# Gathers of a graph layer's mask stage in two column halves of the TensorE array

**Trace summary.** One profiled execution on the slowest core, in us unless ns is written; L12 is line 12 of the kernel. 1 busy time (PEld: TensorE's weight loads), 2 busy tenths in 40 slices (PEclk: granted clock), 3 DMA queues, 4 the chain that ended last, 5 costly groups with the idle time before them and its releaser, 6 DMA issues. The chain is left out here.

```text
span 4063.8 us, 258198 instructions
## 1 busy us (share of the span) xinstructions
PE 3726.6 (92%) x99855; PEld 3570.8 (88%) x99856; DVE 3323.0 (82%) x5561; ACT 2293.6 (56%) x5432; POOL 2420.1 (60%) x4693
## 2 busy tenths in 40 slices
PE   4888758888879999999998999999998999999998
PEld 4777658888859999899997999999997999989998
DVE  7999968888867888788877888878886788878887
ACT  4988858888841111388881111168884111138887
POOL 2667723333325666577774666667775566657776
PEclk8888879999989999999999999999999999999999
DMA  1000169999937777677754777767773777767775
GB/s 36 15 15 14 16 211 333 342 338 335 336 114 234 241 243 249 194 190 190 190 160 162 243 240 248 248 167 190 190 190 111 238 243 248 243 193 191 190 190 154
DMA packets 586269, 800.05 MB, mean 197 GB/s; under 512 B 126790, under 2 KB 528154, under 8 KB 586170
## 3 DMA queue, kind: packets, MB, share of 16 engines
q1 hardware_dynamic: 550106, 719.89, 56.9%
q0 software_dynamic: 36064, 78.85, 6.6%
HBM read 672.34 MB, written 126.04 MB: 196 GB/s over the span
## 5 line engine op out<-in xcount | busy, mean ns | idle before, releaser
L1359 PE MATMUL pre_ps<-rows_a,hot_ab 128*128 128x64 bf16 x21609 | 1296.1, 193 | 48.1 <-ACT rows_a L1452 23.2
L1359 PE MATMUL pre_ps<-table,hot_ab 128*128 128x64 bf16 x21609 | 1294.9, 193 | 1.7 <-issue 1.7
L1359 PEld LDWEIGHTS pre_ps<-rows_a,hot_ab 128*128 128x128 fp8e4 x21609 | 1127.6, 98 | 78.1 <-issue 54.7
L1593 POOL TENSOR_TENSOR message<-message 128x448 f32<-128x448 f32 x1029 | 948.5, 934 | 322.2 <-DVE message L1661 321.7
L1359 PEld LDWEIGHTS pre_ps<-table,hot_ab 128*128 128x128 fp8e4 x21609 | 1129.1, 98 | 0.6 <-issue 0.6
L1643 DVE SCALAR_TENSOR_TENSOR message<-pre_ps,all_w 128x448 f32<-128x448 f32 x1029 | 642.9, 625 | 280.6 <-PE pre_ps L1359 193.2
L1403 PE MATMUL pre_ps<-table,hot_ab 128*128 128x64 bf16 x21609 | 805.7, 194 | 19.8 <-DVE message L1661 9.1
L1403 PEld LDWEIGHTS pre_ps<-table,hot_ab 128*128 128x128 fp8e4 x21609 | 763.9, 98 | 22.8 <-issue 22.1
L1500 ACT ACTIVATE message<-pre_ps 128x448 bf16<-128x448 f32 x1029 | 674.1, 674 | 165.0 <-DVE pre_ps L1655 139.2
L1655 DVE TENSOR_TENSOR pre_ps<-pre_ps,mask 128x448 f32<-128x448 f32 x735 | 465.0, 633 | 209.5 <-PE pre_ps L1403 187.4
L1626 DVE TENSOR_REDUCE logit<-message 128x7 f32<-128x448 f32 x1029 | 626.8, 609 | 0.0
(11 more groups left out here) (195 smaller groups left out, 5526.0 us busy)
## 6 DMA issues: line engine op xcount, KB each, us to landing
hot_ab<-hot_scratch SPq DMA_DIRECT2D x2058, 224.0 KB, 4.0
hot_scratch<-hot SPq DMA_DIRECT2D x343, 336.0 KB, 5.8
both<-hot_scratch SPq DMA_DIRECT2D x147, 784.0 KB, 5.1
places<-slots_scratch POOLq DMA_DIRECT2D x196, 224.0 KB, 6.3
places<-slots_scratch POOLq DMA_DIRECT2D x98, 336.0 KB, 7.3
slots_scratch<-bins SPq DMA_DIRECT2D x392, 16.0 KB, 1.4
out<-res SPq DMA_DIRECT2D x1, 1536.0 KB
raw<-in_src SPq DMA_DIRECT2D x1, 768.0 KB
```

The source lines that it names most:

```text
L1359: last = nc.tensor.matmul(pre_ps[g][:, j, :], hot[:, b, g, end, j * P:(j + 1) * P].bitcast(FP8), table, start=end + part == 0, stop=end == ...
L1593: pool.tensor_tensor(message[:, g, :, 2, :], message[:, g, :, 1, :], top[:, g, :, 1, :, 1], ALU.subtract).then_inc(s["third_ready"], 1)
```

**Old kernel.**

- time, median of 2 runs: 4063.51 us (4062.88 to 4064.14)
- profiled execution: time; span: 4065.69 us; 4063.8 us
- TensorE matmul (PE) busy: 3726.6 us, 92%, 99,855 instructions
- TensorE weight load (PEld) busy: 3570.8 us, 88%, 99,856 instructions
- VectorE (DVE) busy: 3323.0 us, 82%
- ScalarE (ACT), GpSimd (POOL) busy: 2293.6 us, 56%; 2420.1 us, 60%
- mean granted TensorE clock: 0.965
- first mask stage, about: 1200 to 1700 us

**Computes.**

```python
h = jnp.maximum(_layernorm(x, axis=-1), 0.0)
x = x + _L0_gnn_ref(h, src, dst, 6250)            # sum of h[src] into dst
h = jnp.maximum(_layernorm(x, axis=-1), 0.0)
# then, in each of 3 layers l (row = src, col = dst):
f1 = jax.nn.relu(x[row] @ nb_W[l] + nb_b[l])
f2 = jax.nn.relu(x[col] @ self_W[l] + self_b[l])
h = jax.nn.relu(jnp.concatenate([f1, f2], axis=1) @ att1_W[l] + att1_b[l])
log_alpha = (h @ att2_W[l] + att2_b[l])[:, 0]
mask = jnp.clip(jax.nn.sigmoid(log_alpha) * (ZETA - GAMMA) + GAMMA, 0.0, 1.0)
rowsum = jax.ops.segment_sum(mask, row, num_segments=n) + 1e-06
d_inv_sqrt = jnp.clip(rowsum ** (-0.5), 0.0, 10.0)
vals = mask * d_inv_sqrt[row] * d_inv_sqrt[col]
x = jax.ops.segment_sum(vals[:, None] * x[col], row, num_segments=n)
out = out + x
```

**Change tried.** In `gather` each matmul becomes two. Each loads 64 columns of the one-hot matrix (64 edge slots) into one column half of the array, streams the same 64 columns of the table, and writes 64 partitions of the same PSUM bank. The two halves stand next to each other in the order of instructions.

```diff
+    HALF = P // 2
...
                         for end in range(2):
                             for part in range(PARTS):
                                 table = rows[:, b, part * D:(part + 1) * D] if end == 0 else k.table_d[:, d, part, :]
-                                last = nc.tensor.matmul(pre_ps[g][:, j, :], hot[:, b, g, end, j * P:(j + 1) * P].bitcast(FP8),
-                                                        table, start=end + part == 0, stop=end == 1 and part == 2)
+                                for at in (0, HALF):
+                                    edges = hot[:, b, g, end, j * P + at:j * P + at + HALF].bitcast(FP8)
+                                    last = nc.tensor.matmul(pre_ps[g][at:at + HALF, j, :], edges, table, start=end + part == 0,
+                                                            stop=end == 1 and part == 2, tile_position=(0, at),
+                                                            skip_group_check=True)
                     last.then_inc(s["gathered"], 1)
```

**Outcome.** Change in run time: +47.4%.

The changed kernel takes 5986.76 us (5986.13 to 5987.4, 2 runs) against 4063.51 us: a ratio of 1.474, interval 1.470 to 1.477, 1,923 us more. The time went to the mask stages, and in them mostly to TensorE standing still for want of instructions.

What follows compares the result with a forecast made beforehand. The prediction took TensorE to bound the mask stage: slow, overlapped half-wide loads add 10.5 ns to each of 43,218 gathers, 454 us on top of the kernel before, giving about 4,500 us, range 4,020 to 5,150.

Steps and rivals of the forecast that it cites:

- the cost that it gave for slower, slow loads of half width: Gathers of the mask stage: half-wide loads go at the slow rate, 454 us more; slower by over 2% had chance 0.62.
- TensorE sets the pace of the mask stage, and its cost goes to the end: Mask stage: TensorE busy 99.2 of 100 us, VectorE 82.7; a gather's cost reaches the end almost one for one.
- The sequencer can issue a load and a matmul in 14 ns, so two halves could fit into 28 ns: Gathers: issue rate read from the mask sums, 49 in 0.89 us less a 0.22 us tail; against 29.1 ns a gather today.
- Two halves stream side by side: Gathers: column halves stream at once, as the mask sums' column quarters do at 14.0 ns each.
- Half-wide loads at a slow rate make a gather 39 to 40 ns: Gathers, middle case: about 25 + 14 ns with both halves' loads overlapped; about 4,500 us.
- the forecast 10.5: Middle case: 10.5 ns added to each of 43,218 gathers by slow half-wide loads, 454 us.
- The range ended at 5,150 us: Whole kernel: top of the range 4,020 to 5,150 us; loads in series gave 5,140 us.
- slow loads in both forms: Gathers: half-wide loads overlapped, 39 to 40 ns, about 4,500 us; or in series, 54 ns, 5,140 us.

**Why the prediction went the right way and missed the size.**

The main cause: twice the matmuls made the body of TensorE's row loop grow from 1,423 to 2,599 instructions, and a body of that length is loaded again from memory in every round. The instruction queue moved 14.91 MB instead of 1.00, and the engine waited for code. With full-width loads and the streamed columns split in two, which has the same number of instructions and no column halves, the kernel took 5995.84 us against 5986.76 us for the change. With halves in one of the seven groups (1,591 instructions) it took 4091.95 us and the queue moved 1.05 MB; with halves in two (1,759) it took 5248.45 us and the queue moved 11.27 MB. So the jump comes with the length of the code. And with halves in every gather but half of the gathers left out, so that the body had 1,423 instructions again, the queue moved 1.00 MB and the kernel took 3999.99 us: halves alone bring no loading of code.

That the prediction went the right way is mostly luck: the cost that it gave for slower, slow loads of half width, makes some 110 to 200 of the 1,923 us (below). Point by point:

- *TensorE sets the pace of the mask stage, and its cost goes to the end.* Right: VectorE's waits for the gathers rose to 2204 us, and its busy time stayed at 3,321 us.
- *The sequencer can issue a load and a matmul in 14 ns, so two halves could fit into 28 ns.* This is the step that failed: the prediction put no other cost on twice the instructions, and their loading cost most of the 1,923 us. The 14 ns were read from a burst of 49 matmuls, and such a rate holds only while the instructions are there. The page before had the clue: 258,198 instructions executed and 1.00 MB loaded, so the loops ran from code that stayed in place, and the change nearly doubled the longest of them. The Trainium skill (Runtime: NRT & Kernel Launch, Instruction fetch mechanics) gives TensorE's instruction memory as 128 KiB or 2,048 instructions, refilled in blocks of 16 KiB, and says that a taken branch whose target is not in the current window of two pages has to wait for a fetch. The packets here agree (14.91 MB in 910 is 16.4 KB each). The sizes do not: a body of 1,759 instructions was already loaded again, and one of 1,591, which by these sizes is some six blocks long (an estimate), was not; the measurement decides.
- *Two halves stream side by side.* Right: at full clock a half starts every 15.8 ns where a full matmul with the same 64 streamed columns started every 29.1 ns, so a gather costs 31.7 ns.
- *Half-wide loads at a slow rate make a gather 39 to 40 ns.* Wrong in size. A load of 64 columns does last longer than one of 128, 113 ns against 98 (medians), as the 112 ns of 64 f32 columns had suggested, and the Trainium skill (TensorEngine Tiling (Array Packing), Restrictions) agrees with it: no fast weight load under column tiling. But the loads overlap with the streams (both were busy for all of a 0.75 us window at full clock), and only 2.6 ns of the forecast 10.5 arrive. For all 43,218 gathers that is about 110 us, an estimate. With halves in one group and the code in place the whole kernel lost 28 us, and seven times that is 196 us; this one also has some 0.1 us more at each change between full width and halves. So the halves alone would have made the kernel some 3 to 5% slower, an estimate.
- *The range ended at 5,150 us.* It held slow loads in both forms, and nothing that stops the engine.

Where the 1,923 us are: TensorE's idle time put down to issue in the gathers and mask sums is 1223 + 233 us, and it was some 20 us before in all; its busy time grew by 497 us. Of the latter the halves' own price at full clock is about 110 us; part of the rest is work done at 1.2 GHz, as the mean granted clock fell from 0.965 to 0.888, and no run separated it. It matters little here, since the packets set the time: a round of two rows took 19.6 us before (9.8 us a row in the trace), and 19.6 + 1,923 / 72 = 46.3 us after, for 849 / 72 = 11.8 more packets, 3.9 us a packet. With the streamed columns split and full-width loads, TensorE was busy 544 us longer and waited 526 us less for code, and the same packets took the same time.

Two readings stay open. Why a packet takes some 4 us was not tried; the kernels that loaded code again show 3.9 to 4.5 us. And the limit is known only to lie between 1,591 and 1,759 instructions here; how it depends on where the body begins was not tried.

**What to carry to other kernels.**

Before splitting instructions in a long unrolled loop, count the loop's body and look at the instruction queue of the page: a few packets for hundreds of thousands of executed instructions mean that the loops run from code that stays, and growth past the limit cost 1,157 us here for 42 matmuls a row, which had cost 28 us below it. "Issue" waits every few microseconds in the middle of a run of matmuls, with more on that queue, were the mark of it. Then measure the new operation in a part of the loop that still fits: here one group of seven showed the price of the halves, 28 us, without the loading of code.

**What was not expected of the hardware.**

- A body of 1,591 instructions stayed in place and one of 1,759 did not; past that at least the whole body came again in each round, not only what was over: 8.7 packets a round for 1,759 instructions. Between halves in two and in seven groups 840 more instructions brought 3.1 more packets a round, some 270 instructions a packet (an estimate), so the body of 1,759 is about 6.5 packets; why more came was not tried.
- Loaded again in this kernel, code came at about one 16 KB packet in 4 us, and the 270 instructions or so of a packet, 135 loads with their matmuls, take TensorE 135 x 15.8 ns = 2.1 us at full clock (an estimate).
- Behind waits of 6.52 us (ended at 1493.59 us) and 6.44 us (1540.73 us) in the changed kernel the granted clock was 0.50 for some 8 and 6 us, with 53 ns a gather. Between them, behind seven waits of 1.2 to 3.9 us, six halves took 0.095 us, the pace at full clock; but behind one of 3.06 us that ended at 1470.55 us the clock fell within 2.4 us (0.68 in the mean).
